# One level of Strassen's algorithm in the two 4096 x 4096 layers of an attention and feed-forward kernel

**Profile.** How to read it: one execution, slowest core, us unless ns; L and a number is a source line. 1 busy time by engine, 2 the same in 40 slices (tenths; PEclk the granted TensorE clock), 3 DMA queues, 4 the chain that set the end, 5 groups by cost and what they waited for, 6 DMA issues and landing times.

```text
span 3124.0 us, 36665 instructions; the slowest of 8 cores (3116.7 to 3124.0 us)
## 1 busy us (share of the span) xinstructions
PE 3075.1 (98%) x14768; PEld 1414.3 (45%) x14768; DVE 458.7 (15%) x672; ACT 443.0 (14%) x599; POOL 399.9 (13%) x761
## 2 busy tenths in 40 slices
PE   6999999989999999999999999999999999999998
PEld 2444444434444444444444444444444444444443
DVE  1335555531110000000000032110000000000004
ACT  1333333331110000000000001110000000000000
POOL 1000000001111111111111201111111111111110
PEclk9999999989999999999999999999999999999999
DMA  9530333645555555555555754555555555555562
GB/s 159 100 55 29 80 81 77 136 109 78 76 77 77 75 77 76 76 78 75 77 87 86 108 122 88 77 76 78 74 78 78 75 77 77 75 81 85 86 96 95
DMA packets 119394, 263.20 MB, mean 84 GB/s; under 512 B 14016, under 2 KB 15168, under 8 KB 114624
## 3 DMA queue, kind: packets, MB, share of 16 engines
q0 software_dynamic: 109008, 226.57, 48.6%
q1 hardware_dynamic: 10224, 34.28, 3.1%
HBM read 470.55 MB, written 16.78 MB: 156 GB/s over the span
## 4 chain that ended last, share of the span: by engine, by line
PE 98%; DMA 1%; DVE 0%; POOL 0%; issue 0%; ACT 0%; DVEq 0%; ACTq 0%; POOLq 0%
PE ps L439 57%; PE ps L414 14%; PE ps L364 9%; PE ps L343 8%; PE ps L452 7%; PE pst L355 1%; PE ps L325 1%; DMA xqi<-xqT 1%; POOL wk L232 0%; POOL xqi L233 0%; DVE oacc L494 0%; PE ps L347 0%; ACT qx L602 0%; DVE bst L498 0%; DVE oacc L486 0%
## 5 line engine op out<-in xcount | busy, mean ns | idle before, releaser
L439 PE MATMUL ps<-afm,wb 128*128 128x512 bf16 x4096 | 884.4, 379 | 0.0
L439 PE MATMUL ps<-bfm,wb 128*128 128x512 bf16 x4096 | 884.4, 379 | 0.0
L439 PEld LDWEIGHTS ps<-afm,wb 128*128 128x128 bf16 x4096 | 400.8, 98 | 483.3
L439 PEld LDWEIGHTS ps<-bfm,wb 128*128 128x128 bf16 x4096 | 400.8, 98 | 483.3
L263 POOL DMA_DIRECT2D wb<-wall x640 | 337.7, 529 | 1977.2 <-PE ps L439 1402.2
L414 PE MATMUL ps<-qx,wb 128*128 128x512 bf16 x2048 | 445.0, 381 | 1.5 <-ACT qx L602 1.5
L414 PEld LDWEIGHTS ps<-qx,wb 128*128 128x128 bf16 x2048 | 201.0, 98 | 245.1 <-issue 5.2
L578 DVE TENSOR_TENSOR zb<-ps,s3b 128x1024 f32<-128x1024 f32 x16 | 19.5, 1222 | 1903.9 <-PE ps L452 1903.9
L364 PE MATMUL ps<-vj,pt 128*128 128x512 bf16 x1088 | 246.6, 379 | 2.8 <-DVE oacc L494 1.6
L343 PE MATMUL ps<-kj,qx 128*128 128x512 bf16 x1088 | 246.6, 379 | 1.3 <-DVE qx L474 1.3
L452 PE MATMUL ps<-w3r,afm 128*128 128x512 bf16 x1024 | 221.3, 379 | 0.0
(11 more groups left out here) (53 smaller groups left out, 689.3 us busy)
## 6 DMA issues: line engine op xcount, KB each, us to landing
wb<-wall POOLq DMA_DIRECT2D x640, 256.0 KB, 3.8
kj<-xk POOLq DMA_DIRECT2D x16, 1024.0 KB, 14.6
vj<-xv POOLq DMA_DIRECT2D x16, 1024.0 KB, 14.7
w3r<-wall POOLq DMA_DIRECT2D x64, 256.0 KB, 11.1
xr<-xqtok SPq DMA_DIRECT2D x16, 512.0 KB, 4.3
x1d<-oacc SPq DMA_DIRECT2D x16, 512.0 KB, 2.9
xr<-x1d SPq DMA_DIRECT2D x16, 512.0 KB, 3.8
out<-zb SPq DMA_DIRECT2D x16, 512.0 KB, 2.6
```

What stands on the lines that cost most here:

```text
L439: mm = e.matmul(bank(b + 2 * ct + th), wt[:, d4 * 256 + ct * 128:d4 * 256 + (ct + 1) * 128], src[:, dd, th * 512:(th + 1) * 512], start=(d ...
```

**Old kernel.**

- time, median of 3 runs: 3123.48 us (3121.69 to 3123.53)
- the profiled execution: its own time, and the span of its slowest core: 3125.73 us, 3124.0 us
- spans of the 8 cores: 3116.7 to 3124.0 us
- PE (TensorE matmul) busy: 3075.1 us, 98%, 14768 matmuls
- DVE (VectorE) busy: 458.7 us, 15%
- ACT (ScalarE) busy: 443.0 us, 14%
- POOL (GpSimd) busy: 399.9 us, 13%
- mean DMA rate, granted TensorE clock: 84 GB/s, 0.995

**Reference program.**

```python
def _L0_attn_ref(x, W):
    kv = x @ W.T
    K, V = kv[..., :d], kv[..., d:]
    scores = jnp.einsum('bqd,bkd->bqk', x, K) + mask      # causal
    return x + jnp.einsum('bqk,bkd->bqd', _softmax(scores), V)
def _L0_ffn_ref(x, ...):                                  # all w*_w, h*_w are -1, 0 or 1
    h = _silu(_tlin(x, w1_w, w1_s)) * _tlin(x, w2_w, w2_s)    # 1024 -> 4096
    h = gelu(_tlin(h, h1_w, h1_s))                            # 4096 -> 4096
    h = gelu(_tlin(h, h2_w, h2_s))                            # 4096 -> 4096
    return _tlin(h, w3_w, w3_s)                               # 4096 -> 1024
x = _layernorm(x + _L0_attn_ref(x, W))                    # x: (2, 8192, 1024) float32
x = _layernorm(x + _L0_ffn_ref(x, ...))
```

**Modification.** Each square layer is split in quarters: output and input features in halves (16 tiles each), and the 1024 tokens in halves of 512. The four quarter products of the output are made from seven products instead of eight (Winograd's form of Strassen's algorithm). One step `g` now makes four tiles, two output tiles for both token halves, by seven runs of 16 matmuls. VectorE makes the four sums of weight quarters at each step (`s1` to `s4`, 128x2048 bf16, SBUF only), the four sums of activations once a layer (`tsum`, 128x8192 bf16 each, in parts), and the sums of products out of PSUM (`u2`, `u3`, `c22`, `c21`, `c12`, 128x512 float32). ScalarE copies the first product out of PSUM and applies four GELUs of 128x512. The weights of a step come in four loads of 512 KB into six buffers of 128x2048, which change their roles from step to step. The chunk ring of `w1` and `w2` has 6 buffers. The normed rows of the second token half go to HBM and come back into `xf1`, and all 32 slices of `w3` are loaded at the end of the second layer.

```diff
+BLK_O = OACC_O
+T_O = (K_O[0], K_O[1], V_O[1], WV_O)
+C_O = (QX_O, QX_O + 16384, 180224)
+SIL_O = C_O[2] + 8192
+S3B_O = C_O[1]
+ZB_O = (C_O[1] + 4096, C_O[1] + 8192)
+XS_O = (C_O[1] + 12288, C_O[2])
+W_O = (V_O[0], V_O[0] + 4096, V_O[0] + 8192, V_O[0] + 12288, X1B_O, X1B_O + 4096)
+U_O = X1B_O + 8192
+NRING = 6
...
+SLICES = [d for d in range(32) if d % 16 != 15] + [15, 31]
+PARTS = ((0, 4), (4, 8), (8, 12), (12, 15), (15, 16))
+PRODUCTS = ("p1", "p6", "p5", "p7", "p2", "p4", "p3")
+DONE = {p: i + 1 for i, p in enumerate(PRODUCTS)}
+def weight_buffers():
+    at = [dict(a11=3, a12=2, a21=4, a22=5, s1=0, s2=1)]
+    for g in range(1, 32):
+        b = at[-1]
+        at.append(dict(a21=b["a11"], a22=b["s1"], a11=b["a21"], s1=b["a12"], s2=b["a22"], a12=b["s2"]))
+    return at
+BUFS = weight_buffers()
...
+    QUARTERS = [dict(b11=blk[:, 0], b12=blk[:, 1], b21=blk[:, 2], b22=blk[:, 3]),
+                dict(b11=cc[0], b12=blk[:, 1], b21=cc[1], b22=cc[2]),
+                dict(b11=blk[:, 0], b12=blk[:, 1], b21=blk[:, 2], b22=blk[:, 3])]
+    def ring(n):
+        return ww[n % NRING // 2][:, 1024 * (n % 2):1024 * (n % 2 + 1)]
...
     def load_weights(e):
         for t in range(2):
-            for kind, i in stream:
-                if kind == "s":
-                    G = 320 * t + i
-                    if G >= NWB:
-                        e.wait_ge(TCH, G - NWB + 1)
-                    e.dma_start(out=wb[G % NWB][:], in_=wall[spos[i]]).then_inc(WBD[G % NWB], 16)
-                else:
-                    e.wait_ge(TCH, 320 * t + (64 if i < 8 else 313 + (i - 8) // 4))
-                    if 32 * t + i >= 8:
-                        e.wait_ge(W3D[i % 8], 16 * (4 * t + i // 8))
-                    e.dma_start(out=w3r[i][:], in_=wall[rpos[i]]).then_inc(W3D[i % 8], 16)
-    def wait_chunk(e, t, n):
-        G = 320 * t + n
-        e.wait_ge(WBD[G % NWB], 16 * (G // NWB + 1))
-    def wait_slice(e, t, d):
-        e.wait_ge(W3D[d % 8], 16 * (4 * t + d // 8 + 1))
+            if t:
+                e.wait_ge(TP, 7 * 32)
+            for n in range(64):
+                if n >= NRING:
+                    e.wait_ge(TCH, 64 * t + n - NRING + 1)
+                e.dma_start(out=ring(n), in_=w12[n]).then_inc(RING[n % NRING], 16)
+                if n == 40:
+                    e.wait_ge(TT, len(TR))
+                    e.wait_ge(VAG, NSLOT)
+                    e.dma_start(out=ww[BUFS[0]["a21"]][:], in_=wh[0, 1, 0]).then_inc(A21D, 16)
+                    e.dma_start(out=ww[BUFS[0]["a22"]][:], in_=wh[0, 1, 1]).then_inc(A22D, 16)
+                    e.dma_start(out=ww[BUFS[0]["a11"]][:], in_=wh[0, 0, 0]).then_inc(A11D, 16)
+            e.wait_ge(TCH, 64 * t + 60)
+            e.dma_start(out=ww[BUFS[0]["a12"]][:], in_=wh[0, 0, 1]).then_inc(A12D, 16)
+            for g in range(1, 32):
+                b, before = BUFS[g], 7 * (32 * t + g - 1)
+                e.wait_ge(TP, before + DONE["p1"])
+                e.wait_ge(VS2, 32 * t + g)
+                e.wait_ge(VS3, 32 * t + g)
+                e.dma_start(out=ww[b["a21"]][:], in_=wh[g, 1, 0]).then_inc(A21D, 16)
+                e.wait_ge(TP, before + DONE["p5"])
+                e.dma_start(out=ww[b["a22"]][:], in_=wh[g, 1, 1]).then_inc(A22D, 16)
+                e.wait_ge(TP, before + DONE["p7"])
+                e.dma_start(out=ww[b["a11"]][:], in_=wh[g, 0, 0]).then_inc(A11D, 16)
+                e.wait_ge(TP, before + DONE["p3"])
+                e.dma_start(out=ww[b["a12"]][:], in_=wh[g, 0, 1]).then_inc(A12D, 16)
+            for i in range(32):
+                e.wait_ge(TP, 7 * (32 * t + 31) + DONE[("p6", "p5", "p7", "p4")[i // 8]])
+                if 32 * t + i >= 8:
+                    e.wait_ge(W3D[i % 8], 16 * (4 * t + i // 8))
+                e.dma_start(out=w3r[i][:], in_=w3t[i]).then_inc(W3D[i % 8], 16)
...
+        e.dma_start(out=x1fd, in_=qx[:, :, 1024:2048]).then_inc(X1F, 16)
+        for t in range(2):
+            e.wait_ge(TP, 7 * 32 * (t + 1))
+            if t == 0:
+                e.wait_ge(X1F, 16)
+                e.dma_start(out=xf1[:], in_=x1fd).then_inc(X1F, 16)
...
+            for g in range(32):
+                hidden_tile(e, t, g)
...
+    def hidden_tile(e, t, g):
+        l, o = divmod(g, 16)
+        G, b = 32 * t + g, 4 * ((g + 1) % 2)
+        x, y, z = bank(b), bank(b + 1), bank(b + 2)
+        w, q = BUFS[g], QUARTERS[l]
+        first = o == 0
+        def product(out, weights, rows, start, sums=None, made=None):
+            for k in range(16):
+                if first and sums is not None:
+                    for part, (k0, k1) in enumerate(PARTS):
+                        if k == k0:
+                            e.wait_ge(VT[sums], 5 * (2 * t + l) + part + 1)
+                if first and made is not None and k in (0, 15):
+                    if l:
+                        e.wait_ge(made, 32 * t + (15 if k == 0 else 16))
+                    elif k == 0:
+                        e.wait_ge(VGATE, 32 * (t + 1))
+                mm = e.matmul(out, ww[weights][:, k * 128:(k + 1) * 128], rows[:, k, :],
+                              start=(start and k == 0), stop=(k == 15),
+                              skip_group_check=not start)
+            mm.then_inc(TP, 1)
+        if g < 2:
+            e.wait_ge(VGATE, 32 * t + 31 + g)
+        else:
+            e.wait_ge(SG11, G - 1)
+            e.wait_ge(VC21, G - 1)
+            e.wait_ge(VC12, G - 1)
+        e.wait_ge(A11D, 16 * (G + 1))
+        product(x, w["a11"], q["b11"], True, made=SG11 if l else None)
+        e.wait_ge(VS2, G + 1)
+        product(y, w["s2"], tsum[1], True, sums=1)
+        e.wait_ge(VS1, G + 1)
+        product(z, w["s1"], tsum[0], True, sums=0)
+        e.wait_ge(VS3, G + 1)
+        e.wait_ge(VU2, G + 1)
+        product(y, w["a21"], tsum[2], False, sums=2)
+        e.wait_ge(A12D, 16 * (G + 1))
+        e.wait_ge(SP1, G + 1)
+        product(x, w["a12"], q["b21"], False, made=SG21)
+        e.wait_ge(A22D, 16 * (G + 1))
+        e.wait_ge(VU3, G + 1)
+        product(y, w["a22"], tsum[3], False, sums=3)
+        e.wait_ge(VS4, G + 1)
+        e.wait_ge(VC22, G + 1)
+        product(z, w["s2"], q["b22"], False, made=SG22)
...
+        def sums_of_rows(t, l, i, part):
+            q = QUARTERS[l]
+            k0, k1 = PARTS[part]
+            if i == 1:
+                e.wait_ge(VT[0], 5 * (2 * t + l) + part + 1)
+            elif i == 3:
+                e.wait_ge(VT[1], 5 * (2 * t + l) + part + 1)
+            if l == 0:
+                e.wait_ge(VGATE, 32 * t + k1 + (0 if i == 0 else 16))
+            else:
+                e.wait_ge(TP, 7 * (32 * t + 15) + DONE[("p5", "p6", "p7", "p4")[i]])
+                for made in ((SG12, SG11), (SG22,), (SG22, SG12), (SG21,))[i]:
+                    e.wait_ge(made, 32 * t + k1)
+            a, b = ((q["b12"], q["b11"]), (q["b22"], tsum[0]), (q["b22"], q["b12"]), (q["b21"], tsum[1]))[i]
+            e.tensor_tensor(out=tsum[i][:, k0:k1, :], in0=a[:, k0:k1, :], in1=b[:, k0:k1, :],
+                            op=Alu.subtract).then_inc(VT[i], 1)
+        def s1(t, g):
+            G, w = 32 * t + g, BUFS[g]
+            if g:
+                e.wait_ge(TP, 7 * (G - 1) + DONE["p2"])
+                e.wait_ge(VS4, G)
+            else:
+                e.wait_ge(TCH, 64 * t + 62)
+            e.wait_ge(A21D, 16 * (G + 1))
+            e.wait_ge(A22D, 16 * (G + 1))
+            e.tensor_tensor(out=ww[w["s1"]][:], in0=ww[w["a21"]][:], in1=ww[w["a22"]][:],
+                            op=Alu.add).then_inc(VS1, 1)
+        def s3(t, g):
+            G, w = 32 * t + g, BUFS[g]
+            e.wait_ge(VS1, G + 1)
+            e.wait_ge(A11D, 16 * (G + 1))
+            e.tensor_tensor(out=ww[w["a21"]][:], in0=ww[w["a11"]][:], in1=ww[w["a21"]][:],
+                            op=Alu.subtract).then_inc(VS3, 1)
+        def s2(t, g):
+            G, w = 32 * t + g, BUFS[g]
+            e.wait_ge(VS1, G + 1)
+            e.wait_ge(A11D, 16 * (G + 1))
+            if g:
+                e.wait_ge(TP, 7 * (G - 1) + DONE["p4"])
+            else:
+                e.wait_ge(TCH, 64 * t + 64)
+            e.tensor_tensor(out=ww[w["s2"]][:], in0=ww[w["s1"]][:], in1=ww[w["a11"]][:],
+                            op=Alu.subtract).then_inc(VS2, 1)
+        def s4(t, g):
+            G, w = 32 * t + g, BUFS[g]
+            e.wait_ge(TP, 7 * G + DONE["p6"])
+            e.wait_ge(A12D, 16 * (G + 1))
+            e.tensor_tensor(out=ww[w["s2"]][:], in0=ww[w["a12"]][:], in1=ww[w["s2"]][:],
+                            op=Alu.subtract).then_inc(VS4, 1)
+        def bank_of(g, i):
+            return bank(4 * ((g + 1) % 2) + i)
+        def u2(t, g):
+            G = 32 * t + g
+            e.wait_ge(TP, 7 * G + DONE["p6"])
+            e.wait_ge(SP1, G + 1)
+            if G:
+                e.wait_ge(SG12, G)
+            e.tensor_tensor(out=u2s[:], in0=bank_of(g, 1), in1=p1s[:], op=Alu.add).then_inc(VU2, 1)
+        def u3(t, g):
```

(149 more changed lines are left out.)

138 lines of the change are left out of this document (63 added, 75 removed).

**Estimate beforehand.** The prediction took TensorE, holding 98% of the span, to bound the kernel. From 3123.5 us it took 221 for dropped matmuls and added 18 for layer borders: 2920 us, with a range of 2905 to 2962 us.

**After the run.** Run time went down by 6.4%.

The changed kernel takes 2924.05 us (median of four; lowest 2923.07), against 3123.51 us before, 199.5 us less: the ratio is 0.936, with a 95% interval from 0.9347 to 0.9374. The profiled execution took 2923.79 us, with a span of 2922.3 us on its slowest core.

A forecast was written before the change was run, and what follows sets the result against it.

The forecast's parts named there:

- The removed term: Square layers on TensorE: seven products instead of eight drop 1024 matmuls of 0.216 us, taking 221 us off the critical path.
- The steps between the borders: Steady 24.2 us steps of the square layers: VectorE's added sums, at most 13 us, and loads hide, by 2 us or more.
- the load of a11: Tightest load of a step: issued after the fourth product, at 13.8 us, it should take 5 to 7 us.
- The layer borders: Entry to the first square layer and border at step 15, both twice: 12 to 50 us of stall, 18 likeliest.
- The price of a sum of 2048 16-bit elements: VectorE weight sums: estimated 2.3 us at the float32 pace; no row showed 16-bit operands, so half that time was also considered.
- the low bound: Lower end of the range for stalls at the layer borders over both passes: 12 us.
- The upper bound of that term: Upper end of the range for stalls at the layer borders over both passes: 50 us.
- The wait at the border between the layers: Step 15: next step's u2 waits behind four activation sums; some 20 us stall at float32 pace, about 6 at half its time.
- the entry of the first layer: Entering the first square layer, once in each of two passes: a stall of 0 to 5 us.
- The four activation sums: VectorE at step 15: four sums of 8192 elements, up to 34 us, ahead of the next step's u2.
- The strongest way to a slower kernel: 512 KB loads or VectorE's chain stall TensorE over 3.5 us in each of 64 steps: about 3140 us; chance of slower 0.03.

**Why the prediction was right.**

The forecast was 2920 us, in a range from 2905 to 2962 us; measured were 2924.05 us.

The main cause is the work taken from TensorE. The kernel was bound by TensorE (98% busy), the square layers had no idle time, and seven products for eight leave out 1024 of 8192 matmuls at 0.216 us: 221 us. What shows it: a step of the changed kernel lasts 24.18 us, exactly its 112 matmuls, and with an eighth product computed in every step, all sums and loads kept, a step lasts 27.62 us and the kernel takes 3134 and 3137 us, slower than the kernel before (3123.5 us). The gain comes from the dropped product alone; the new loads and the sums bring none of their own.

Point by point:

- The removed term, 221 us. Right. The two passes' square layers came down by 101.4 and 103.3 us, and by 108.9 us each in the run in which only the order of two VectorE operations at the layer border was changed, against 110.5 us in the estimate.
- The steps between the borders, where the added sums and loads were to hide behind TensorE's 24.2 us with 2 us or more to spare. Right, with more room than that. VectorE's second weight sum ended 3.9 us before the product that reads it, as the load of a11 took about 6 us (5 to 7 were said) and a weight sum 1.22 us (at most 2.3 were said). With the sums made to take 2.29 us each, TensorE still waited only 0.2 us in all between the borders.
- The layer borders, for which 12 to 50 us were said, with 18 as likeliest. They cost 9.1 + 7.3 = 16.4 us over seven eighths of the old time. Where it was right: it named the operation, u2 standing behind four activation sums. The price of a sum of 2048 16-bit elements was left open between 2.3 us and half of it; it is 1.22 us, and at half the float32 time the waits between the layers had been put at about 6 us a pass; they were 5.5 and 4.5 us. What the sum had no term for is the clock behind a gap: in the first pass the waits were 0.5, 1.7 and 3.8 us, and behind the 3.8 us gap TensorE ran for 5 us at the granted clock of 0.50, which cost 2.6 us more (1.7 us in the second pass). Without it the borders would have cost some 12 us, the low bound; that the likeliest value of 18 came so near is in this part luck. With u2 moved ahead of the fourth sum, the gap and the slow stretch went together and the kernel took 2911 us.
- The upper bound of that term, 50 us, was too low. With all sums at 2.29 us for 2048 elements, the square layers lost 34 us in each pass, 68 us in both, so this term alone would have been 18 us over its bound, and the kernel, at 2975 to 2978 us, outside the range. The wait at the border between the layers had been put at 20 us and was 18.5. What was mis-sized was the entry of the first layer (6.9 us of waiting against 0 to 5) and the slow matmuls behind the waits, some 8 us a pass, which were not in the sum at all. The four activation sums had been put at up to 34 us; at this pace they take 37 us (each 3 x 2.29 + 1.75 + 0.69 us).
- The last layer was missing from the sum. It took 117.9 us in the first pass against 110.5 us before, because the 2 MB reload of the second token half (13.0 us to landing) is issued at the moment at which the slices of `w3` are loaded; with the reload issued after the fourth output tile it took 110.5 us again and the kernel 2914 to 2917 us. The prediction never looked at this stage, although the diff moves the `w3` loads and adds the reload. That its 7.4 us left the forecast only 4 us low is in part luck: the border term was 1.6 us too high, and the attention stage, whose operations are the same, took less by 3.7 us in the profiled executions, on another core (about 1 us of that is left when medians are compared).
- The strongest way to a slower kernel, over 3.5 us of waiting in each of the 64 steps. It didn't happen: no step between the borders waits, and with sums at twice their time all of them together wait 0.2 us.

What stays open: whether loads slower than 6 us would bring waits into the steps was not tried, and the 1.7 us that remains in each pass after u2 was moved was not followed further than its waits for `tsum` and for the second weight sum, 1.3 us in one pass. Why a gap of 1.93 or 2.45 us left the clock at 1.00 and one of 2.25 us between other waits did not, the runs don't tell, nor would one gap of 3.8 us with no wait ahead of it be known from them. The activation sums are kept in bf16; what their rounding does to the accuracy of the output was not measured.

**What to carry to other kernels.**

When an algorithm trades matmuls for VectorE work, cost it in three places: the steady step, where the sums hide as long as the step of TensorE is longer than the longest chain of load, sum and product, the borders between layers, where all sums over the activations fall due at once, and every stage whose buffers or loads the diff moves. At a border, order the sums by who waits for them: one that is needed two products later belongs behind the small operation that is needed now, which here was worth 13 us for no work at all. Keep bulk reloads away from a stretch in which the DMA engines already are fully busy: moving one such reload of 2 MB was worth 7 us here.

**What the runs showed of the hardware.**

- VectorE's pace depends on the form of the instruction. A sum of two 16-bit operands of 2048 elements took 1225 ns as a tensor_tensor and 2293 ns as a scalar_tensor_tensor with a factor of 1.0, same operands and same result. The kernel here had used the first form; with the second, the borders cost 52 us more.
- A gap of TensorE can cost more than its length. After waits of 1.68 and 3.81 us with 3.85 us of work between them, the granted clock was at 0.50 (1.2 GHz) for the next 5 us and the matmuls came 0.427 us apart; where the first wait was 0.51 us (another core) or 0.70 us (the second pass) it was 0.66 over 5 us. With a single wait of 0.77 us at the same place it stayed at 1.00, and so it did behind waits of 1.93 us (an eighth product in each step) and 2.45 us (sums at the float32 pace). Short waits close together lowered it too: five waits of 0.6 to 1.2 us within 8 us, in the last layer, went with 0.69 and 0.63 over the 10 us from the second of them on. The Trainium skill (TensorE: Matmul & The Clock Gate, "What's actually happening") has TensorE fall to 1.2 GHz when idle and return under sustained work; the trace agrees, with 0.50 behind the gap and 0.99 over the 5 us of unbroken matmuls that follow.
- In its profiled execution the changed kernel, with all eight cores at work and TensorE 98% busy on the slowest, had mean granted clocks of 0.992 to 0.994 over a span of 2.9 ms; the kernel before had 0.994 to 0.997.
